# A fused gated cross-attention and FFN block: the plan of its key steps, and 16 of the first group's maxima by another route

## What was changed

- The 26 chunks of a group are put in another order: per pair of heads four full ones, the four short ones, then the other full ones.
- Stages, suffix sums, the norms of the columns, the statistics and the FFN tiles get other steps; statistics and the scaling of the hidden row are cut in pieces. FFN tiles of the middle start six steps later.
- The first six maxima of group 1 move from ahead of the steps into steps 0 to 5, beside the six of the old plan there.
- Of group 0's maxima the 16 of chunks 0 and 1 go another way: TensorE writes them to banks 0 to 3, ScalarE copies them to f16 in SBUF, VectorE folds two copies by elementwise maxima to 128 columns per head and reduces these. Ten stay as they were.
- The ones in the last rows of kst (both now by GpSimd, behind the first row statistics) and the gates' tanh (behind the stages) come later; all value tiles are loaded ahead of the heads, and at the border of a sequence the first four tiles of the next one ahead of the heads.

```diff
     for hp in range(PAIRS):
+        full, last = [], []
         for qt in range(QT):
             end = NEAR + P * (qt + 1)
             for c in range((end + 511) // 512):
-                chunks.append((hp, qt, c, 512 * c, min(512 * c + 512, end)))
+                k0, k1 = 512 * c, min(512 * c + 512, end)
+                (full if k1 - k0 == 512 else last).append((hp, qt, c, k0, k1))
+        chunks += full[0:4] + [last[2], last[0], last[1], last[3]] + full[4:]
     CH = len(chunks)
+    PLAIN = [(hp, qt) for hp in range(PAIRS) for qt in range(QT)]
+    DIRECT = [j for j in range(CH) if chunks[j][2] >= 2]
     assert CH == STEPS
 
     AHEAD = 6
 
-    def max_job_at(at):
+    def max_jobs_at(at):
 
         gg, j = divmod(at + AHEAD, STEPS)
-        return (gg + 1, j) if gg + 1 < GALL else None
-
-    STAGE_AT, SUMS_AT, SUF_AT, FINISH_AT, MT_AT = {5: 1, 7: 2, 13: 0}, 7, 11, STEPS - AHEAD, 23
+        early = [(1, at)] if at < AHEAD else []
+        return early + ([(gg + 1, j)] if gg + 1 < GALL else [])
+
+    STAGE_AT, SUMS_AT, SUF_AT, FINISH_AT, MT_AT = {10: 1, 13: 2, 19: 0}, 6, 8, STEPS - AHEAD, 23
+    NORM_AT, X_STATS_AT, OUT_STATS_AT = (8, 9, 14, 16), (12, 13, 14, 15), (6, 7, 8, 9)
     PARTS = (1, 2, 0)
     LAST = GALL * STEPS
     TILES = B * QT
...
 
-        return STEPS * (n + NG) + 9 if n < TILES - QT else LAST + 7 + 13 * (n - TILES + QT)
+        return STEPS * (n + NG) + 15 if n < TILES - QT else LAST + 7 + 13 * (n - TILES + QT)
 
...
             numbered("turn", turned_at(at))
         if gg < GALL and u == SUF_AT:
             numbered("suf", gg)
-        if max_job_at(at) is not None:
-            numbered("max", *max_job_at(at))
+        for job in max_jobs_at(at):
+            numbered("max", *job)
         if gg + 1 < GALL and u == MT_AT:
...
             load_keys(sp, 1)
-            for t in range(3):
+            for t in range(NT):
                 load_values(sp, 0, t)
             sp.wait_ge(dve_free, dve_count["stage", 0, 0])
             for i in range(PAIRS):
                 put_heads(sp, 0, i)
-            for t in range(3, NT):
-                load_values(sp, 0, t)
             put_shift(sp, 0)
             for o in range(2):
                 load_down(sp, o)
...
                     put_out(sp, gg - NG - 1)
+                if g == NG - 1 and b + 1 < B:
+                    for t in range(4):
+                        load_values(sp, b + 1, t)
                 if gg + 2 < GALL:
                     sp.wait_ge(dve_free, dve_count["stage", gg + 2, 0])
                     put_heads(sp, gg + 2, 0)
                 if g == NG - 1 and b + 1 < B:
-                    for t in range(8):
+                    for t in range(4, 8):
                         load_values(sp, b + 1, t)
...
-            nc.gpsimd.memset(kst[0][ST - 1:ST, :, :], 1.0).then_inc(ones_in[0], 1)
-            pool.wait_ge(ones_in[0], 1)
             row_std(pool, 0)
+            pool.wait_ge(rstd_ready, 1)
+            for i in range(2):
+                nc.gpsimd.memset(kst[i][ST - 1:ST, :, :], 1.0).then_inc(ones_in[i], 1)
+            for i in range(2):
+                pool.wait_ge(ones_in[i], 1)
             masked_count(pool, 0)
             pool.wait_ge(idx_in, 16)
...
-                if at >= NG * STEPS and gg % NG == 0 and u == 6:
+                if NG <= gg < GALL and gg % NG == 0 and u == 11:
                     out_row_std(pool, gg // NG - 1)
+                if at == LAST + 6:
+                    out_row_std(pool, B - 1)
                 if gg < GALL - NG and gg % NG == 1 and u == 18:
...
-        def norm_cols(act, gg):
+        def plain_copy(act, m, c):
+            n = 2 * m + c
+            act.wait_ge(plain_mm, n + 1)
+            if n >= NP:
+                act.wait_ge(plain_used, (n - NP) // 2 + 1)
+            nc.scalar.copy(plain[n % NP], ps[:, 2 * (n % 2):2 * (n % 2) + 2, :].rearrange("p a b -> p (a b)")).then_inc(plain_copied, 1)
+
...
                 nc.scalar.activation(xlg[:, qt, :], xs[:, b % 3, qt, g * P:(g + 1) * P], ACT.Identity, bias=nmr[:, qt:qt + 1],
                                      scale=rstd[:, qt:qt + 1]).then_inc(xl_ready, 1)
...
-        def scale_hidden(act, n):
-            v = t_v[tile_set(n)]
+        def scale_hidden(act, n, half_of):
+            v = t_v[tile_set(n)][:, half_of * (I // 2):(half_of + 1) * (I // 2)]
...
             act.wait_ge(consts, 15)
+            stage_high(act, 0, 1)
+            norm_cols(act, 0, range(QT))
+            stage_high(act, 0, 2)
+            stage_high(act, 0, 0)
             act.wait_ge(gate_mm, 1)
             nc.scalar.activation(tg[:, :], ps[:, 0, 0:2], ACT.Tanh).then_inc(gate_th, 1)
-            stage_high(act, 0, 1)
-            norm_cols(act, 0)
-            stage_high(act, 0, 2)
-            stage_high(act, 0, 0)
-            norm_cols(act, 1)
+            for m in range(len(PLAIN)):
+                plain_copy(act, m, 0)
+                plain_copy(act, m, 1)
+            norm_cols(act, 1, range(QT))
             shift_copy(act, 0)
             masked_weight(act, 0)
             for part in PARTS:
                 stage_high(act, 1, part)
-            norm_cols(act, 2)
...
                     masked_weight(act, gg + 1)
-                if u == MT_AT + 2 and gg + 3 < GALL:
-                    norm_cols(act, gg + 3)
+                if gg + 2 < GALL and u in NORM_AT:
+                    norm_cols(act, gg + 2, [NORM_AT.index(u)])
...
-                        scale_hidden(act, n)
+                    if k in (17, 18):
+                        scale_hidden(act, n, k - 17)
...
-            if j == 0:
+            if j == 0 or (gg, j) == (0, DIRECT[0]):
                 pe.wait_ge(hi_done, 3 * gg + 3)
...
+        def plain_turn(pe, m, c):
+            hp, qt = PLAIN[m]
+            n = 2 * m + c
+            if n >= 2:
+                pe.wait_ge(plain_copied, n - 1)
+            elif n == 0:
+                pe.wait_ge(gate_th, 1)
+            else:
+                pe.wait_ge(ps_clear, 1)
+            if n == 0:
+                pe.wait_ge(hi_done, 3)
+            for i in range(2):
+                rows = slice(HD * (2 * hp + i), HD * (2 * hp + i + 1))
+                last = nc.tensor.matmul(ps[:, 2 * (n % 2) + i, :], qTh[rows, 0, qt * P:(qt + 1) * P],
+                                        kTh[rows, 0, 512 * c:512 * c + 512], start=True, stop=True)
+            last.then_inc(plain_mm, 1)
...
             pe.wait_ge(consts, 15)
+            stage_turn(pe, 0, PARTS[0])
+            stage_turn(pe, 0, PARTS[1])
             pe.wait_ge(gin, 32)
             nc.tensor.matmul(ps[:, 0, 0:2], onesf[0:1, :], gates[0:1, :], start=True, stop=True).then_inc(gate_mm, 1)
-            for part in PARTS:
-                stage_turn(pe, 0, part)
-            for j in range(CH):
-                max_turn(pe, 0, j)
+            stage_turn(pe, 0, PARTS[2])
+            for m in range(len(DIRECT)):
+                if m < len(PLAIN):
+                    plain_turn(pe, m, 0)
+                    plain_turn(pe, m, 1)
+                max_turn(pe, 0, DIRECT[m])
             shift_turn(pe, 0)
             for part in PARTS:
                 stage_turn(pe, 1, part)
-            for j in range(AHEAD):
-                max_turn(pe, 1, j)
-            pe.wait_ge(gate_th, 1)
...
-                if max_job_at(at) is not None:
-                    max_turn(pe, *max_job_at(at))
+                for job in max_jobs_at(at):
+                    max_turn(pe, *job)
...
                 dve.wait_ge(m_ready, gg)
             both = slot(("max", gg, j)).rearrange("p (a b) -> p a b", a=2)
             nc.vector.tensor_reduce(mch[:, qt, 2 * hp:2 * hp + 2, c], both[:, :, 0:k1 - k0], AX.X, ALU.max).then_inc(dve_free, 1)
 
+        def plain_max(dve, s, m):
+
+            hp, qt = PLAIN[m]
+            n = 2 * m
+            a = plain[n % NP].rearrange("p (h k) -> p h k", h=2)
+            b = plain[(n + 1) % NP].rearrange("p (h k) -> p h k", h=2)
+            dve.wait_ge(plain_copied, n + 2)
+            s.step(nc.vector.tensor_tensor(a, a, b, ALU.max))
+            s.settle()
+            s.step(nc.vector.tensor_tensor(b[:, :, 0:256], a[:, :, 0:256], a[:, :, 256:512], ALU.max))
+            s.settle()
+            s.step(nc.vector.tensor_tensor(a[:, :, 0:128], b[:, :, 0:128], b[:, :, 128:256], ALU.max))
+            s.settle()
+            nc.vector.tensor_reduce(mch[:, qt, 2 * hp:2 * hp + 2, 0], a[:, :, 0:128], AX.X, ALU.max).then_inc(plain_used, 1)
+
         def max_finish(dve, s, gg):
-            dve.wait_ge(dve_free, dve_count["max", gg, CH - 1])
+            dve.wait_ge(dve_free, dve_count["max", gg, CH - 1 if gg else DIRECT[-1]])
+            if gg == 0:
+                dve.wait_ge(plain_used, len(PLAIN))
...
         @block.vector
         def _(dve):
             nc.vector.memset(ps[:, 2:4, :], 0.0).then_inc(ps_clear, 1)
-            nc.vector.memset(kst[1][ST - 1:ST, :, :], 1.0).then_inc(ones_in[1], 1)
             dve.wait_ge(consts, 15)
```

(99 more changed lines are left out.)

## The computation

```python
scores = jnp.einsum('bhqd,bhkd->bhqk', qh, kh) / math.sqrt(hd)   # q: 4 x 512, k: 4 x 1601
scores = jnp.where(ki <= qi + (Sk - Sq), scores, -10000.0)
attn = jax.nn.softmax(scores, axis=-1)
x = x + tanh(g_xattn[0]) * merge_heads(attn @ v)                 # q = layernorm(x), k = v = ctx
t = silu(qlinear(qx, w_gate)) * qlinear(qx, w_up)                # qx = fp8 of scaled layernorm(x)
x = x + tanh(g_ffn[0]) * qlinear(fp8 of scaled t, w_down)        # 512 -> 1408 -> 512
```

## Where the time went without the edit

| | before |
|---|---|
| median of 3 runs | 1178.14 us (1177.34 to 1181.32) |
| profiled execution | 1182.7 us, span 1181.0 us, mean granted TensorE clock 0.94 |
| TensorE matmul (PE) busy | 985.9 us, 83% |
| VectorE (DVE) busy | 855.3 us, 72% |
| ScalarE (ACT) busy | 651.4 us, 55% |
| GpSimd (POOL) busy | 327.4 us, 28% |
| first scores (L787) start | 58.65 us |
| chain that ended last | PE 53%, DVE 24%, issue 12%, POOL 5%, ACT 5% |

### Its profile

One profiled execution on the slowest core, in us unless ns is written; L12 is line 12 of the kernel. 1 busy time (PEld: TensorE's weight loads), 2 busy tenths in 40 slices (PEclk: granted clock), 3 DMA queues, 4 the chain that ended last, 5 costly groups with the idle time before them and its releaser, 6 DMA issues.

```text
span 1181.0 us, 20945 instructions
## 1 busy us (share of the span) xinstructions
PE 985.9 (83%) x7770; PEld 405.3 (34%) x7770; DVE 855.3 (72%) x1406; ACT 651.4 (55%) x1326; POOL 327.4 (28%) x334
## 2 busy tenths in 40 slices
PE   4698898888899989999899989989999999874453
PEld 1233333333333333333333333333333333332231
DVE  8778777887777677767878786867876775244773
ACT  2165656676656556565656565656565656552331
POOL 3013323332112232222323122222222323233452
PEclk9998988999999999989999999999999999886676
DMA  7933322221941212125712212118410110000000
GB/s 148 168 100 98 112 62 64 78 75 50 127 83 42 78 26 65 29 57 81 111 51 65 66 28 58 37 50 115 81 39 24 34 33 2 9 1 9 10 10 18
DMA packets 155117, 70.67 MB, mean 60 GB/s; under 512 B 111032, under 2 KB 142856, under 8 KB 155016
## 3 DMA queue, kind: packets, MB, share of 16 engines
q1 hardware_dynamic: 153256, 63.57, 25.9%
q0 software_dynamic: 1760, 5.77, 1.7%
HBM read 39.08 MB, written 4.19 MB: 37 GB/s over the span
## 4 chain that ended last, share of the span: by engine, by line
PE 53%; DVE 24%; issue 12%; POOL 5%; ACT 5%; DMA 0%; POOLq 0%; SPq 0%; DVEq 0%; ACTq 0%
PE ps L811 17%; DVE mch L1005 11%; PE ps L787 10%; PE ps L725 6%; PE ps L832 6%; PE ps L852 3%; DVE ff L931 2%; PE ps L730 2%; DVE ff L927 2%; DVE ff L923 1%; ACT pr L590 1%; DVE ff L1083 1%; PE ps L753 1%; PE ps L758 1%; POOL t_q L410 1%
## 5 line engine op out<-in xcount | busy, mean ns | idle before, releaser
L590 ACT ACTIVATE pr<-ps 128x512 f32<-128x512 f32 (+4 forms) x832 | 396.7, 529 | 257.3 <-PE ps L793 138.3
L1005 DVE TENSOR_REDUCE mch<-ps 128x2 f32<-128x1024 f32 (+4 forms) x416 | 433.5, 1056 | 75.4 <-PE ps L725 48.8
L811 PE MATMUL ps<-pr,vf 128*33 128x512 f32 (+4 forms) x1664 | 387.8, 546 | 0.0
L787 PE MATMUL ps<-qst,kst 97*64 97x512 f16 (+4 forms) x1600 | 254.1, 376 | 14.9 <-ACT pr L590 12.3
L725 PE MATMUL ps<-kTh,qTh 32*128 32x512 f16 (+4 forms) x832 | 157.4, 376 | 65.7 <-DVE mch L1005 36.7
L725 PEld LDWEIGHTS ps<-kTh,qTh 32*128 32x128 f16 x832 | 39.9, 92 | 285.8 <-DVE mch L1005 107.8
L787 PEld LDWEIGHTS ps<-qst,kst 97*64 97x64 f16 (+1 forms) x1600 | 77.1, 112 | 108.8 <-ACT pr L590 56.2
L811 PEld LDWEIGHTS ps<-pr,vf 128*33 128x33 f32 (+1 forms) x1664 | 87.5, 114 | 59.9 <-issue 8.5
L422 POOL TENSOR_TENSOR xs<-xs,upd 128x256 f32<-128x256 f32 x32 | 23.3, 728 | 272.9 <-DVE upd L1048 272.9
L832 PE MATMUL ps<-wgu,t_T 128*64 128x352 bf16 x896 | 80.5, 326 | 2.5 <-ACT t_T L611 1.5
L1083 DVE SCALAR_TENSOR_TENSOR ff<-ps,scs,wsb 128x352 f32<-128x352 f32 x56 | 32.6, 583 | 62.7 <-PE ps L832 62.4
(11 more groups left out here) (146 smaller groups left out, 1173.0 us busy)
## 6 DMA issues: line engine op xcount, KB each, us to landing
kst<-kTh SPq DMA_DIRECT2D x128, 100.1 KB, 2.2
ksrc<-in_ctx SPq DMA_DIRECT2D x16, 768.0 KB
vf<-in_ctx SPq DMA_DIRECT2D x48, 256.0 KB, 5.1
kst<-kTl SPq DMA_DIRECT2D x64, 100.1 KB, 2.2
xs<-in_x SPq DMA_DIRECT2D x16, 256.0 KB, 3.8
qst<-qTh SPq DMA_DIRECT2D x128, 32.0 KB, 1.9
out<-xs SPq DMA_DIRECT2D x16, 256.0 KB, 2.0
ff<-in_L_ffn_w_down SPq DMA_DIRECT2D x4, 704.0 KB, 4.5
```

What stands on the lines that cost most here:

```text
L590: nc.scalar.activation(pr[0:kn, n % NP, q0:S], ps[0:kn, j, q0:S], ACT.Exp, scale=SCALE).then_inc(ex_done, 1)
L787: last = nc.tensor.matmul(ps[a:e, j, q0:S], kst[s][0:ST, r, k0 + a:k0 + e], qst[s][0:ST, r, q0:S], start=True, stop=(t < DT))
L811: nc.tensor.matmul(ps[64 * j:64 * j + VW, 2 + pp % 2, q0:S], vf[0:kn, t, h, :], pr[0:kn, n % NP, q0:S], start=(t == 0), stop=(t == NT - 1) ...
L1005: nc.vector.tensor_reduce(mch[:, qt, 2 * hp:2 * hp + 2, c], both[:, :, 0:k1 - k0], AX.X, ALU.max).then_inc(dve_free, 1)
```

## Timing with the edit

The edit hardly moved the run time (-0.41%).

| | before | after |
|---|---|---|
| median | 1179.72 us (11 runs) | 1174.85 us (11 runs) |
| ratio to before | | 0.9959, 95% interval 0.9946 to 0.9971 |
| span of the profiled execution | 1181.0 us | 1175.5 us |
| PE / DVE / ACT / POOL busy | 985.9 / 855.3 / 651.4 / 327.4 us | 971.9 / 850.9 / 669.7 / 334.6 us |

What follows compares the result with a forecast made beforehand. The prediction took SyncE's queue to bound the start and TensorE, busy some 60 of 65 us, to fill most of the middle. 1178.1 - 4.3 + 2 - 7 + 0.5 gave about 1169 us, range 1155 to 1180.

Steps and rivals of the forecast that it cites:

- The start: Before the first scores: maxima end 6 us sooner, but SyncE's queue holds the row of maxima; claimed minus 4.3 us.
- Group 0: First group of steps: takes six moved maxima, 6.8 us, where VectorE is busy 51.1 of 66 us; claimed plus 2 us.
- The middle: Middle groups: short maxima beside joins and stages, and spread statistics, may take back TensorE's waits for VectorE; claimed minus 7 us.
- The end: End of the kernel: the middle's last tile starts six steps later but overlaps the next one; claimed plus 0.5 us.

## Looking back

### Why the direction was right and the size was not

**What decided the outcome.** The change shortens the groups of steps away from a border of two sequences and the last two (-14.1 and -9.2 us in the traces) and gives most of it back at the borders. The row of maxima, without which no scores of a group can start, now leaves SyncE's queue late there: TensorE waits 11.4 us for it at three borders, and the groups on either side of a border grew by 17.5 us. With the row sent ahead of the value tiles at the borders, and all value tiles ahead of the second half of the heads, the kernel took 1164.3 us, 0.9861 of before in place of 0.9959. So the order of this queue held back 11.6 us, more than twice the 4.9 us that the change gained. In the traces 11.2 of the 17.5 us went with it (some of it through the clock, which was at its lower level for 17.1 us of these groups in place of 23.9); why the other 6.3 us stay is open.

**The start: the mechanism was right, the term 1 us too large.** The prediction held that the maxima end 6 us earlier, but that the first scores are bound by the queue of SyncE (value tiles, heads, then the row) and move by 4.3 us only. They moved by 3.3 us, from 58.65 to 55.37: the six maxima of group 1 no longer hold them, and the row does. The thirteen value tiles together took the queue 23.7 us, where three and ten apart had taken 21.6, so the row went at 53.55 us and not at 52.1. With all 26 maxima of group 0 reduced by VectorE again the first scores started at 55.22 us and the ratio was 0.9966, the same within the intervals. So the copies to f16 shorten the maxima by 4.7 us (they end at 41.3 us with them, 46.0 without) and the changed kernel by nothing. That the maxima end 3 and not 6 us sooner than before (44.4 us) has two reasons: a join of two copies was estimated at 1.6 us and takes 0.68 + 0.43 + 0.29 + 0.42 = 1.82 us, and VectorE's first maximum starts 1.7 us later (19.43 against 17.69 us).

The Trainium skill, "VectorE: DVE Perf Modes", in its section on the perf-mode tier table, has `tensor_tensor` at twice the rate on bf16 operands in SBUF and `tensor_reduce` at the single rate on them. The trace agrees, with f16 operands: the elementwise maximum of 1024 f16 columns took 0.68 us beside some 1.13 us for a maximum over 1024 f32 columns of PSUM, and the final reduction of 256 f16 columns took 0.42 us, more than the elementwise maximum that makes 256 of them (0.29 us).

**Group 0: the mechanism was right, the size three times too small.** Six more maxima in the first six steps were priced at +2 us by the room that the busy times of the whole group seemed to leave. They do not spread over the group: the chain that ended last runs through VectorE there from 57.0 to 71.8 us, and group 0 grew by 6.7 us (group 1 was 3.0 us shorter). With the six put back ahead of the steps of the changed kernel, group 0 took 67.2 us in place of 73.95 and the kernel 0.9910 of before in place of 0.9959. There they cost nothing, because TensorE waits 5.5 us for the row anyway. In the kernel before they were not hidden: they held the first scores until 58.65 us, though the row had been issued at 52.12 us.

**The middle: the step that failed.** It was priced at -7 us, taken back from TensorE's waits for VectorE, and the row of maxima at the borders stood in it with no term at all. The waits for VectorE hardly changed (16.3 us for maxima against 17.0, and 19.0 us for its other work against 16.8). Groups 2 to 13 together became 3.4 us longer: -14.1 in six of them, +17.5 in the six beside a border. The prediction looked at the queue of SyncE at the start only. The same queue carries 24 transfers of keys and queries (the heads) for each group, the row and, at three borders, 13 value tiles. The change moves the query stage, the transposing of queries that the heads wait for, six steps later: at the first border the heads began at 308.2 us in place of 294.8, and the row went at 321.1 us in place of 316.9. With the four value tiles that the change had put ahead of the heads back behind them, the three waits rose from 11.4 to 32.9 us and the kernel to 1.0121 of before: so that part of the change softens the harm. That the late stage is its root was only partly borne out. With the stage two steps earlier the waits stayed (12.7 us), as the heads then stood behind value tiles whose old contents were still in use, and the kernel slowed to 1.0155, with new waits of 10.0 us for the columns that the stage transposes. The stage at its old step with the rest of the new plan was not tried.

**The end: the sign was wrong.** The tiles that start six steps later were priced at +0.5 us. The part behind the last scores stayed at 127.9 us, and groups 14 and 15 became 9.2 us shorter. In the kernel before with nothing but the later tiles the two were 10.5 us shorter too, so it is their place that does it; yet that kernel took 0.9998 of before, as its group 14 started 8.2 us later. Some of the gain in these groups is the granted clock: 1.00 after, 0.97 and 0.93 before. In group 15, two traces with the same work differ by 2.9 us (49.24 us at 0.93, 46.37 us at 1.00).

So that the direction came out and the time fell inside the range was in part luck. Of the terms -4.3, +2, -7 and +0.5 us the traces show -3.3, +3.7 (groups 0 and 1 together), +3.4 and -9.2: the gain at the end, which was not forecast, stood in for the one in the middle, which did not come.

What stays open is which part of the new order makes the six groups away from a border 14.1 us shorter. Part of it is the clock: 17 us of them were at the lower level (1.2 GHz) before, none after. By the 2.9 us that 6.8 us at that level cost in group 15 this would be some 7 us, an estimate. Two other numbers bear on it. The waits of the scores for exponentials fell from 11.0 to 2.6 us, and with nothing but the later tiles they fell to 3.0 us. But in that kernel groups 5 and 9 still took 66.4 and 67.3 us, each with one wait of 3.1 us for a rounded FFN row that the changed kernel does not have. Open too is why three of the groups beside a border still take 63.7 us with the row first, at a granted clock of 1.00 in two of them, where the kernel before took 61 to 63. In these two TensorE waits 1.7 us at the suffix sums for a maximum, which it does not in the changed kernel.

### What to carry to other kernels

A queue with one issuer is an engine like the others: write down its order at every place where the plan changes, count the issue times ahead of the small transfer that gates the next stage, and send that one first. Work taken out of a prologue gains only as much as it held the prologue up, and it is priced by the steps that it lands in, not by the busy share of the whole stretch. A faster way to compute something gains nothing as long as its result waits behind other transfers.

### What the runs showed of the hardware

- A value tile of 256 KB, moved in 128-byte runs, holds the issuing queue 1.3 us at a border (5.25 us for four) and 1.8 us at the start (23.69 us for thirteen), two to three times as long as a head's keys of 100 KB (0.59 us): the issue, not the landing, is what adds up. The row's issue takes 0.67 us, and the wait for it ends 1.77 us after its start. The Trainium skill, "Perfetto Trace Analysis", in the section on the HWDGE DMA instruction, says that the profiler's interval of such an instruction covers the making of its descriptors and not the movement of its data; these two numbers agree with that.
- A wait may cost more than itself where the granted clock falls with it. In the 3.0 us wait at the third border, which ended at 820.66 us, the clock went to its lower level (1.2 GHz) at 819.8 us and stayed there for 10.2 us, and the group took 66.06 us at 0.93. With the row first it stayed at 2.4 GHz, and the group took 63.70 us. That the wait is the cause was seen side by side and is not shown. The length of the wait does not settle it: behind the second border (2.8 us of wait) only 3.4 us were at the lower level, and with the six maxima back ahead of the steps it was 10.2 us there (2.7 us of wait) and 3.4 us at the third (3.4 us of wait). The two lines are the group behind the third border, after the change and with the row first:

```profile
820.66:886.72 66.06, 60.86 (x475) 24.39 (x476) 48.06 (x80) 38.45 (x78) 16.83 (x17) 0.93 0.31 58
```

```profile
809.75:873.45 63.70, 56.73 (x478) 23.13 (x476) 49.64 (x83) 38.35 (x78) 17.64 (x18) 1.00 0.47 73
```
